# Graph attention: one or two of fourteen K|V rows per group through TensorE one-hots, and the message in PSUM halves

### What does this kernel compute?

```python
h = relu(layernorm(x)); x = x + sage_sage(h)          # passes 0, 1: segment sums
h = relu(layernorm(x)); x = x + conv_conv(h)          # passes 2, 3: attention
h = relu(layernorm(x)); x = x + graph_transformer(h)  # pass 4: attention with an edge bias
h = relu(layernorm(x)); x = x + gin_gin(h)            # passes 5, 6: segment max

# one attention layer: 8 heads of 16 channels
alpha = sum(q[dst] * k[src], -1) * SCALE    # pass 4: + edge_bias[edge_type]
m = segment_max(alpha, dst); a = exp(alpha - m[dst])
out = segment_sum(v[src] * (a / segment_sum(a, dst)[dst]), dst)
```

### What does the change do?

From group 12 on, GpSimd fetches 13 rows of an even group and 12 of an odd one, in each of the three attention passes. The missing last one or two steps of a group (128 edges each) come from TensorE. For each of them a one-hot of [node in tile, tile, edge] lies in DRAM as fp8 (a byte of 56 is 1.0), 410 KB. TensorE multiplies it by the table, split into three bfloat16 parts of 25 tiles: 75 matmuls of 256 columns into one bank of PSUM. ScalarE copies the row into the ring and issues the load of the one-hot after next.

```diff
+        row_hots = dram("row_hots", [ROW_PICKS * HOT_ROWS * P, 1], U8)      # ROW_PICKS = 66
+        kept_bias = dram("kept_bias", [P, STEPS * HEADS])
@@ TensorE
+            def pick_table_row(n, k, it=None):
+                if it is None:
+                    pe.wait_ge(s_hots[n % 2], hots_loaded(n))
+                    if n:
+                        pe.wait_ge(s_row_laid, n)
...
+                hot = row_hot[n % 2].bitcast(F8).rearrange("p (i e) -> p i e", e=P)
+                for t in range(NB):
+                    for a in range(3):
+                        ins = pe.matmul(row_ps, hot[0:NX, t, :], row_parts(k, a, t, t + 1)[0:NX, 0, :],
+                                        start=t == a == 0, stop=t == NB - 1 and a == 2)
+                ins.then_inc(s_row_pick, 1)
@@ ScalarE
+            def lay_pick(k, s, j, n, it=0, each=0):
+                act.wait_ge(s_row_pick, it * each + (n + 1))
+                act.copy(ring[:, s, j, :], row_ps).then_inc(s_row_laid, 1)
+                if n + 2 < (att_number(k) + 1) * ROW_PICKS:
...
+                    act.dma_start(row_hot[n % 2][0:NP, :], row_hots[...]).then_inc(s_hots[n % 2], 16)
@@ near_pass (ScalarE)
                         lay_queries(k, (g + 2) % RING, g % 2, g + 2)
+                        if row_picks(k, g + 2) == 2:
+                            lay_pick(k, (g + 2) % RING, GROUP - 1, row_pick(k, g + 2) + 1)
...
                     lay_rows(k, g % RING, g % 2, g, stored(k, g))
+                    if ROW_FROM <= g + RING < GROUPS:
+                        lay_pick(k, g % RING, GROUP - row_picks(k, g + RING), row_pick(k, g + RING))
@@ run_pass (GpSimd)
-                            pool.wait_ge(s_att, after_b(k, g - RING, 2))
+                            pool.wait_ge(s_att, after_b(k, g - RING, B_STEPS - 1))
...
-                        for j in range(GROUP):
+                        for j in range(GROUP - row_picks(k, g)):
```

The message goes through PSUM in two halves of four heads, in another place of it; TensorE's rows go through the first bank. `OS` has one buffer, and VectorE copies its carry column itself:

```diff
-                chain(v.tensor_tensor(by_edge(msg)..., vals, wts, ALU.mult))
-                if g >= 2:
-                    v.wait_ge(s_rows, rows_base[k] + 2 * (g - 1))
-                chain(v.tensor_tensor_scan(OS[b], dB[b], msg, 0.0, ALU.mult, ALU.add))
+                for i in range(2):
+                    cols, heads = slice(i * HALF, (i + 1) * HALF), slice(i * HEADS // 2, (i + 1) * HEADS // 2)
+                    chain(v.tensor_copy(column(msg_half, 0), column(OS[:, cols], GROUP)))
+                    chain(v.tensor_tensor(by_edge(msg_half)..., vals[:, :, heads, :], wts[:, :, heads, :], ALU.mult))
+                    if g and i == 0:
+                        v.wait_ge(s_rows, rows_base[k] + 2 * g)
+                    chain(v.tensor_tensor_scan(OS[:, cols], dB[b][:, cols], msg_half, 0.0, ALU.mult, ALU.add))
@@ carry_on (ScalarE)
-                act.copy(LA[:, :, 0], LS[:, s, :, GROUP])
-                act.copy(column(msg, 0), column(OS[1 - to], GROUP)).then_inc(s_on, 1)
+                act.copy(LA[:, :, 0], LS[:, s, :, GROUP]).then_inc(s_on, 1)
```

The table is loaded from DRAM in 13 units of two tiles and split by VectorE in part A of groups 0 to 7 (5, 2, 1, 1, 1, 1, 1, 1 units), before the wait for the rows. The parts lie where the edge bias was, so the bias is stored to DRAM ahead of pass 2 and loaded group by group in pass 4:

```diff
+            def split_units(k, g):
...
+                for i in range(sum(UNITS_AT[:g]), sum(UNITS_AT[:g + 1])):
+                    v.wait_ge(s_unit[i % UNIT_BUF], units_loaded(k, i))
+                    for a in range(3):
+                        part = row_parts(k, a, t0, t1)
+                        ins = v.tensor_copy(part, rest)
+                        if a < 2:
+                            step(ins)
+                            step(v.tensor_tensor(rest, rest, part, ALU.subtract))
+                    ins.then_inc(s_split, 1)
```

The one-hots are laid in DRAM once, during pass 0. SyncE clears 66 of them (16 before the first count block, 7 behind each of the next blocks), and GpSimd scatters the ones with 66 indirect DMAs of 128 single bytes, after all clearings and before it fetches the node sums:

```diff
+            def clear_hots(h):
+                first = h * HOT_ROWS * P
+                zeros = LD[:, :, :, :].rearrange("p b h t -> p (b h t)")[:, 0:NB * P // 20].bitcast(U8)
+                sp.dma_start(row_hots[first:first + NB * NP * P, 0].rearrange("(p r e) -> p r e", p=NP, r=5),
+                             zeros[0:NP, :].unsqueeze(1).to_broadcast([NP, 5, NB * P // 5])).then_inc(s_zeroed, 16)
@@ GpSimd
+            pool.wait_ge(s_vec, MARK["hot_at"])
+            pool.wait_ge(s_zeroed, 16 * ROW_PICKS)
+            for h in range(ROW_PICKS):
+                pool.indirect_dma_start(row_hots, bass.IndirectOffsetOnAxis(ap=hot_at[:, h:h + 1], axis=0),
+                                        one_8[:, 0:1], None).then_inc(s_ones, 16)
```

More of the change, by code:

```diff
@@ L61 @@
 SHARE = 7
+ROW_FROM = 12
+ROW_SHARE = (1, 2)
+ROW_TURN = sum(ROW_SHARE)
+ROW_PICKS = (GROUPS - ROW_FROM) // 2 * ROW_TURN
+UNIT = 2
+UNITS = -(-25 // UNIT)
+UNIT_BUF = 3
+UNITS_AT = (5, 2, 1, 1, 1, 1, 1, 1)
+HOT_ROWS = 1 << 12
+CLEAR_FIRST = 16
+CLEAR_EACH = 7
 QROWS = SHARE + 1
@@ L349, in gnn_kernel, with row_parts @@
         columns_turned = work[0:PICKED // 2, columns_at:columns_at + 2 * P].rearrange("p (a e) -> p a e", a=2)
+        rows_in = {k: (KEEP[:, :] if k == 4 else H[:, :, :].rearrange("p i f -> p (i f)")).bitcast(BF16)
+                   .rearrange("p (i f) -> p i f", f=2 * D) for k in range(PASSES) if KINDS[k] == ATT}
+        more_rows = bias_flat[:, 0:(2 * NB - 1) * D].bitcast(BF16).rearrange("p (i f) -> p i f", f=2 * D)
+        odd_row = work[:, ODD_AT:ODD_AT + D].bitcast(BF16).rearrange("p (i f) -> p i f", f=2 * D)
+        def row_parts(k, a, t0, t1):
+            if a == 0:
+                return rows_in[k][:, t0:t1, :]
+            if a == 2 and t1 == NB:
+                return odd_row[:, t0 - (NB - 1):1, :]
+            return more_rows[:, (a - 1) * NB + t0:(a - 1) * NB + t1, :]
         HOT = NB * P // 2
@@ L641, in cin_count @@
             return k - 1
-        def att_number(k):
-            return [j for j in range(PASSES) if KINDS[j] == ATT].index(k)
         def table_count(k):
@@ L1088, in part_a @@
                 if k == 4:
-                    chain(v.tensor_tensor(scores, scores, bias[:, first:first + GROUP, :], ALU.add))
+                    v.wait_ge(s_bias_in[g % BIAS_BUF], 16 * (g // BIAS_BUF + 1))
+                    chain(v.tensor_tensor(scores, scores, bias_in[:, g % BIAS_BUF, :, :], ALU.add))
                 chain(v.tensor_tensor_scan(flat(MS[:, s, :, :]), flat(fences[:, b, :, :]), flat(UA[:, b, 1, :, :]), 0.0,
@@ L2233, in store_linear @@
                     sp.dma_start(block_of(table[k], b), H[0:NP, b0:b1, :]).then_inc(s_table, 16)
+            sp.wait_ge(s_zero, 4)
+            for h in range(CLEAR_FIRST):
+                clear_hots(h)
             sp.wait_ge(s_turned_sb, 1)
@@ L2238, in _ @@
                 store_counts(b)
+                for h in range(CLEAR_FIRST + CLEAR_EACH * b, min(CLEAR_FIRST + CLEAR_EACH * (b + 1), ROW_PICKS)):
+                    clear_hots(h)
                 if b >= 2:
@@ L2343, in run_pass @@
                 with pool.If(slow > 0):
[L2344 to L2350, removed]
+                    for g in range(ROW_FROM):
+                        far_group(k, g % RING, g, g)
+                    with pool.Fori(1, FAR_TURNS + 1) as it:
+                        for i in range(ROW_FROM):
+                            far_group(k, i % RING, it * ROW_FROM + i, ROW_FROM + i)
+                    for g in range((FAR_TURNS + 1) * ROW_FROM, GROUPS):
+                        far_group(k, g % RING, g, g)
                 with pool.Else():
```

166 lines of the change are left out of this document (140 added, 26 removed).

### What does the profiler show before the change?

The page is one execution under the profiler, slowest core; times in us unless marked ns, Lnnn a source line. Parts: engine busy times, 40 slices in busy tenths (PEclk is TensorE's granted clock), DMA queues, the critical chain, the costliest instruction groups (busy, mean ns, idle before and its releaser), DMA issues.

```text
span 5798.7 us, 45652 instructions
## 1 busy us (share of the span) xinstructions
PE 2133.9 (37%) x14635; PEld 1377.7 (24%) x14635; DVE 4532.3 (78%) x6432; ACT 2521.5 (43%) x3136; POOL 3706.4 (64%) x3878
## 2 busy tenths in 40 slices
PE   3897810000002000000020000002599996799996
PEld 2775600000000000000010000001355554455553
DVE  7996867888886787788768888887787875788885
ACT  2341134444442444444424444443455554455553
POOL 1001157777774777777557777774677776777776
PEclk8998955555556555555555555555799998899997
DMA  2123445555553455555435555552244443344443
GB/s 72 78 94 133 154 134 164 163 164 166 167 165 123 157 164 166 172 164 165 135 120 165 163 163 162 162 165 93 87 131 137 130 137 110 113 133 136 130 134 103
DMA packets 257154, 807.79 MB, mean 139 GB/s; under 512 B 72026, under 2 KB 108938, under 8 KB 253123
## 3 DMA queue, kind: packets, MB, share of 16 engines
q0 software_dynamic: 162688, 416.67, 24.9%
q1 hardware_dynamic: 94279, 389.14, 18.9%
HBM read 473.23 MB, written 332.30 MB: 139 GB/s over the span
## 4 chain that ended last, share of the span: by engine, by line
POOL 60%; issue 20%; DVE 10%; PE 6%; DMA 2%; ACT 1%; SPq 0%; DVEq 0%; POOLq 0%
POOL arena L2309 59%; PE pair_ps L1959 4%; DVE outs L914 2%; DVE work L1133 1%; DMA arena<-table,src_i 1%; PE banks_ps L1935 1%; POOL H L2309 1%; PE banks_ps L1823 1%; DVE banks_ps L1129 1%; DVE H L1041 0%; DVE pair_ps L1085 0%; DVE UA L1087 0%; PE pair_ps L1975 0%; DVE bias L1041 0%; DVE bn_st L697 0%
## 5 line engine op out<-in xcount | busy, mean ns | idle before, releaser
L2309 POOL DMA_INDIRECT arena<-table,src_i x3596 | 3446.0, 958 | 1104.6 <-issue 1092.8
L1835 PE MATMUL pair_ps<-ident,tails 128*128 128x128 f32 x9 | 2.7, 440 | 3093.0 <-DVE tails L1239 3093.0
L1085 DVE TENSOR_TENSOR pair_ps<-pair_ps,arena 128x1792 f32<-128x1792 f32 x168 | 341.5, 2033 | 526.9 <-DMA arena<-table,src_i 526.8
L992 DVE TENSOR_TENSOR_SCAN outs<-arena,banks_ps 128x1920 f32<-128x1920 f32 x112 | 465.2, 4154 | 362.7 <-ACT banks_ps L1681 362.2
L1835 PEld LDWEIGHTS pair_ps<-ident,tails 128*128 128x128 f32 x9 | 1.5, 213 | 3095.2 <-DVE tails L1239 3095.2
L1857 PE MATMUL pair_ps<-bias,arena 128*128 128x384 bf16 x4050 | 689.4, 330 | 38.8 <-DVE bias L1007 38.8
L1133 DVE TENSOR_TENSOR_SCAN work<-work,banks_ps 128x1920 f32<-128x1920 f32 x168 | 697.7, 4153 | 5.8
L1857 PE MATMUL pair_ps<-work,arena 128*128 128x384 bf16 x4050 | 681.6, 328 | 0.0
L1555 ACT ACTIVATE LD<-DE 128x112 f32<-128x112 f32 x168 | 49.8, 296 | 1201.9 <-DVE DE L1094 1201.9
L1695 ACT COPY outs<-outs 128x1792 f32<-128x1792 f32 (+1 forms) x114 | 370.4, 3251 | 416.2 <-DVE outs L992 416.2
L1575 ACT COPY outs<-work 128x1792 f32<-128x1792 f32 x171 | 541.0, 3166 | 0.0
(11 more groups left out here) (320 smaller groups left out, 4029.4 us busy)
## 6 DMA issues: line engine op xcount, KB each, us to landing
rows_att<-outs SPq DMA_DIRECT2D x165, 1008.0 KB, 4.3
rows_plain<-outs SPq DMA_DIRECT2D x110, 896.0 KB, 4.1
arena<-table,src_i POOLq DMA_INDIRECT x3596
kept_counts<-arena SPq DMA_DIRECT2D x15, 2000.0 KB, 6.4
bias<-sources SPq DMA_DIRECT2D x108, 192.0 KB, 5.0
arena<-kept_counts SPq DMA_DIRECT2D x10, 2000.0 KB, 8.3
outs<-kept_counts SPq DMA_DIRECT2D x5, 2000.0 KB, 8.1
table<-arena SPq DMA_DIRECT2D x18, 512.0 KB, 3.0
```

Of the source, the lines that this page charges most:

```text
L992: v.tensor_tensor_scan(sums_plain, decay_plain, msg, 0.0, ALU.add, ALU.max).then_inc(s_agg, 1)
L1085: chain(v.tensor_tensor(prod, prod, ring[:, s, :, 0:D], ALU.mult))
L2309: pool.indirect_dma_start(dst, None, tab, bass.IndirectOffsetOnAxis(ap=idx, axis=0))\
```

### How long did it take before?

| | us |
|---|---|
| median of three runs | 5797.51 |
| the profiled execution | 5800.43 |
| its span, first to last instruction | 5798.7 |
| busy: VectorE | 4532.3 (78%) |
| busy: GpSimd | 3706.4 (64%) |
| busy: ScalarE | 2521.5 (43%) |
| busy: TensorE | 2133.9 (37%) |

### What was predicted before the run?

GpSimd's fetches were taken to bound the attention passes at 17.74 us a group. Gains of 71.0 us each in passes 2 and 3 and 62.2 in pass 4, less 4.5 set-up, made 199.7: 5598 us, range 5575 to 5625.

### What happened to the run time?

New time over old: 0.9665, so faster.

The changed kernel takes 5604.51 us (median of 4 runs, 5602.38 to 5605.78) against 5798.16 beside it: a ratio of 0.9665, 95% interval 0.9649 to 0.9682. Forecast were 5598 us. The profiled execution took 5603.43 us, its span is 5601.8.

What follows compares the result with a forecast made beforehand.

Steps and rivals of the forecast that it cites:

- Fewer fetches: GpSimd, attention passes: 66 fewer fetches a pass at 1.2545 us, a mean group of 15.86 us, gain 80.3 us a pass.
- The charge of 2 us a pass: GpSimd fetches beside the splitting's 13 casts: 0.16 us longer each, 2 us a pass; the skill's rule gave 17.
- Pass 4: Last attention pass: VectorE takes over as bound at 16.05 us a group, period taken as 16.1, net gain 62.2 us.
- Halves: VectorE's product and scan in two halves: +0.16 us each; with column copies and gaps +0.92 us a group.
- Tails: Pass's end, behind the rows of group 54: three VectorE second parts of 0.92 us, 2.8 us later a pass.
- Splitting: Table split on VectorE, groups 0 to 7: 2.5 us a pass, 3.5 in pass 4, plus 2 for fetches beside casts.
- TensorE: TensorE's picked rows: about 9.0 us each with semaphores, three in 27 of 31.7 us per two groups, so covered.
- Rival (b): TensorE bounds the passes through its clock: at 0.64 a period of 20.4 us, 6150 us in all; chance 0.08.
- Set-up: Before the passes: 3 us for clearings and 1.5 for small VectorE operations, 4.5 in all; 66 scatters hidden.
- Rival (c): Set-up: one-hot clearings hold back the count stores, +20 to +160 us, 5658 with +60; chance 0.07.
- (a): VectorE bounds throughout through uncounted gaps and waits: with 1 us more a period of 16.7, 5688 us; chance 0.16.
- (d): GpSimd sets everything in all three passes and all costs hide: gain 236 us, 5562 us; chance 0.09.

Runs made afterwards that it cites:

- e1: Changed kernel with the window move's mask copied once a pass to PSUM and read from there: 5565.94 us, ratio to before 0.9598.
- e9: Changed kernel with the move's mask copied once a pass, four bytes a flag as in e1, but into SBUF: 5606.02 us, ratio 0.9665.
- e6: Kernel before the change with one edit, the window move's mask read from PSUM: 5775.22 us, ratio 0.9959.
- e7: Changed kernel with TensorE multiplying each one-hot by the first of the table's three parts only, 25 products a row: 5603.35 us, ratio 0.9663.
- e8: Changed kernel with two rows from TensorE in every group from 12 on, 88 one-hots: 5828.25 us, ratio 1.0052.
- e5: Changed kernel with all added work kept, but GpSimd fetching all 14 rows of every group again: 5810.82 us, ratio 1.0021.

### Why was the prediction right, point by point?

- **Fewer fetches.** 198 fewer, as said. "Still at 1.25 us" was wrong: 1.284 in passes 2 and 3. This is the mis-sized term, 0.3 us a group or about 13 us a pass in passes 2 and 3, and e1, with 15.81 and 15.82, shows that without it the forecast 15.86 stands. I counted a collision for the splitting's casts and none for the move, which ran beside the fetches in six groups of seven of the kernel before. The 1.2545 us that I carried over held a little of it, 16 fetches with 3.2 us in 700 (2000 to 2700); in the changed kernel it is 28 with 13.8 us in 640. That the fetches now fall earlier into the move is seen; why is not shown.
- **Which operation collides.** I put the fetch of 1.11 us in the earlier trace rows (502.90 to 504.01) down to the cast that began beside it. The row of the kernel before that I should have asked for is the one ahead of that cast:

```profile
502.49 0.69 DVE L1298 TENSOR_TENSOR H<-H,KEEP 128x512 f32<-128x512 f32 x1
```

The fetch began inside this addition of two SBUF operands and ended 0.83 us after its end at 503.18; the cast began only after the fetch. A cast alone holds a fetch up too, when the fetch begins inside it. A case from the splitting in the changed kernel:

```profile
899.46 0.43 DVE L1188 CAST H<-work 128x512 bf16<-128x512 f32 x1
899.57 1.13 POOL L2510 DMA_INDIRECT arena<-table,src_i  x1 [0.30 <-issue]
899.91 0.69 DVE L1191 TENSOR_TENSOR work<-work,H 128x512 f32<-128x512 f32 x1
```

This fetch ended at 900.70, 0.82 us after the cast and only 0.1 us after the subtraction, so it is the cast that held it. In the three passes of the changed kernel ten fetches that began 0.07 to 0.17 us into a cast of the splitting took 1.06 to 1.17 us and ended 0.82 after it; 23 that began within 0.04 us of a cast's start took 0.95; and those that began some 0.4 us into a subtraction of 0.69 us took 1.08 to 1.12. Put down to the operation in which the fetch began, the casts cost 0.2, 1.6 and 0.2 us in passes 2, 3 and 4, the subtractions 1.1, 0.2 and 1.1. The charge of 2 us a pass was of the right size, but the row it was read from shows a fetch held by an addition. The Trainium skill, SBUF — State Buffer, "Who interferes with whom", has beside its sentence on casts, which I weighed, another: a VectorE instruction with two SBUF inputs contends with a GpSimd instruction that reads SBUF. The traces agree with that one (1.40 us against 0.95, and e1 against e9). On casts they agree that a fetch can be held, but the 17 us a pass did not come.
- **Pass 4.** 16.06, forecast 16.05 to 16.1: VectorE bounds it. It gained 74.7 and not 62.2 us, mainly because its own period before was 17.95, not 17.74 (0.21 us in 43 groups, 9 us) and because the splitting cost next to nothing: I took one stretch of pass 3 for all three passes, and e6 shows that 0.30 of the 17.95 was the move's.
- **Halves.** 1096 and 2153 ns, forecast 1094 and 2.16 us. The column copy takes 270 ns, where I took 230 and had 271 as upper bound; two copies, 0.08 us a group. VectorE's own cycle in pass 3, the period less its wait, is 16.21 - 0.52 = 15.69, forecast 15.67.
- **Tails.** From the first product of group 54 to the end of the last scan it is 2.8, 2.8 and 2.9 us more than before, forecast 2.8.
- **Splitting.** 4.5 us charged in passes 2 and 3 and 5.5 in pass 4. From the first fetch of a pass to the first product of group 12 it is 1.3, 0.1 and 0.0 us less than before, where the one fetch that group 12 saves is worth 1.25: the splitting costs 0 to 1.2 us. VectorE makes up its delay in groups 8 to 11, the end that I had called 0. (By my own terms the delay by group 7 was 3.6 us in group 1 and 0.76 in each of six more, 8.2 and not 6.)
- **TensorE.** Rows 8.90 us apart when back to back, forecast 9.0. It is covered up to 3 rows in 32 us (e7) and not at 4 (e8). Rival (b) did not come: the clock is 0.92.
- **Set-up.** 2.6 us, charged 4.5. Rival (c) did not come at 66 clearings. The scatters took 127 us and not the 83 that I worked out: 50 of the 66 began inside VectorE's making of the one-hots for the counts (L987, two SBUF operands) and took 1.57 us in the median, the other 16 took 0.97. At 66 that is still covered.
- **Rivals (a) and (d).** VectorE bounds pass 4 only, as forecast, so neither (a), VectorE throughout, nor (d), GpSimd throughout, came.

So 5598 against 5604.51 is closer than its terms: a gain forecast 4.7 and 12.5 us too large in passes 2 and 3 and 12.5 too small in pass 4, and 1.9 too much charged for the set-up. The mechanism was right; that these errors nearly cancel was luck.

### What carries over to other kernels?

Where GpSimd's fetches are the bound, look for every VectorE operation with two SBUF operands that runs beside them, and put one operand in PSUM: here a mask of 56 columns, copied once a pass, was worth 39 us. Casts from SBUF to SBUF belong on that list (no run here moved one). Take the period of a loop from each of its passes and not from one, since what falls beside what differs from pass to pass. When work is moved to an idle engine, do the added work once without the saving (e5) and once at a larger share (e8, 88 rows for 66): the first shows what it costs, the second where its cover ends.

### What did the hardware show?

- A fetch that begins while VectorE reads two operands from SBUF, or casts 512 columns from SBUF to SBUF, ends some 0.8 us after that operation, or after its own 0.95 us if that is later (1.72 us beside the move, 3.84 beside the 3.49 us of L1507, up to 1.17 beside a cast of 0.42). Where a subtraction had begun only 0.02 us before the fetch, the fetch took 0.94 and the subtraction 0.74 or 0.75 instead of 0.69; where a cast had begun up to 0.04 us before it, the cast took 0.48 or 0.49 instead of 0.43.
- After a gap of some 4 us TensorE began at the lower of its two levels. The wait in the changed kernel, windows of 2 us, columns as above:

```profile
2412.00:2414.00 2.00, 2.00 (x20) 1.66 (x17) 1.97 (x2) 0.00 (x1) 1.39 (x3) 1.00 0.26 80
...
2418.00:2420.00 2.00, 1.59 (x8) 1.18 (x9) 1.97 (x2) 0.27 (x1) 1.52 (x2) 0.50 0.75 279
2420.00:2422.00 2.00, 2.00 (x14) 1.51 (x13) 1.90 (x4) 0.00 (x0) 1.39 (x3) 0.64 0.96 366
2422.00:2424.00 2.00, 2.00 (x20) 1.79 (x19) 1.90 (x4) 1.72 (x2) 1.70 (x2) 1.00 0.55 164
```

TensorE stands idle for some 4 us from 2414 on, starts at 0.50 (1.2 GHz) and is at 1.00 (2.4 GHz) again by 2422; the copy of that row comes 10.4 us after the one before it, not 8.9. In e7, with a third of the products, the granted clock of the stretch is 0.66, and that costs nothing there.
